# A Mamba-2 block with a ternary MLP: the weight setup moved into the main program, loaded in two column blocks, with matmuls on the idle TensorE

## The chip, the cores and the metric

The kernel runs on one core of a Trainium2 chip. The metric is the device time of one execution in microseconds (us); smaller is better.

## What is computed

The input is two sequences of 4096 rows of 512 numbers, f32. The reference normalises each row, runs a Mamba-2 layer on it and adds the result, then normalises again, runs an MLP with ternary weights and a low-rank part, and adds that. The change touches the first of these alone:

```python
zxbcdt = u @ in_proj_w.T                  # u: normalised rows, 512 -> 2320 columns
z = zxbcdt[..., :DIM_SSD]                 # 1024 columns
xBC = zxbcdt[..., DIM_SSD:DIM_SSD + CONV_DIM]   # 1280 columns: x, B, C
dt_raw = zxbcdt[..., DIM_SSD + CONV_DIM:]       # 16 columns, one for each head
xconv = conv_b + sum((conv_w[:, k] * xp[:, k:k + L, :] for k in range(DIM_CONV)))
xBC = jax.nn.silu(xconv)
dt = jax.nn.softplus(dt_raw + dt_bias)
A = -jnp.exp(A_log)
y = _ssd(xh, dt, A, Bm, Cm) + xh * D[:, None]   # chunked scan over 128 rows
y = y * jax.nn.silu(z)
```

## The kernel before

There are two programs one after the other: `phase1` (layer norm, input projection, convolution, scan, gating; it writes the gated rows to memory) and `phase2` (output projection and MLP). The change is in `phase1`.

`phase1` works in 32 units of 256 rows (`TOK`), two sequences in turn. Each engine has its own list of instructions, written out by hand, and they wait for each other by semaphores; `wait(eng, signal, unit, k)` waits until a signal has come k times in that unit. `over_units` runs `step` for every unit: the first two and the last two straight, the others in a loop. A step of TensorE does the scan of its unit and the projections of the next one, so the first unit's projections stand ahead of the steps, in a prologue (`u0 = Unit(0, 0)` on each engine).

Products of f32 precision are made of three matmuls in the faster reduced form (fp32r): each operand is split into a high part and a low part (`mm3`, L109). For the weights, `w_raw` is loaded from memory, ScalarE copies it to `w_hi` (L233) and VectorE subtracts to get `w_lo` (L251); for the normalised rows, TensorE transposes a chunk of 128 rows into the bank `ps_t` (L423), ScalarE writes `xnT_hi` (L620, `xn_high`) and VectorE `xnT_lo` (L787, `xn_low`). There is one such bank, so the second chunk's transposes wait until the first chunk's low part is done.

The weights' columns are z (0 to 1023), x, B and C (1024 to 2303) and dt (2304 to 2319). The prologue of TensorE uses them in this order: `project_x` five times, 24 matmuls each, then `project_dt` (L118, L119) with the 16 dt columns copied to `w_dt`, then `project_z` four times. The four banks `ps_x` are used in turn; the fifth `project_x` waits until ScalarE has read the first one (`raw_copy`, L638 and L648). VectorE's convolution (L843) reads what ScalarE copied.

In the kernel before, all of the setup is a block of its own ahead of this: the sync engine's queue (SP) issues the four weight rows blocks (L215), the constants, among them `cb` with 1280 single elements (L223), and last the first two x blocks (L227); ScalarE and VectorE split the whole weight; VectorE fills nine tiles (L239 to L247). The main block follows when every engine has left the first. There VectorE takes the row statistics (`statistics`, L764), GpSimd the root (`ln_root`, L125 and L127), VectorE normalises (L779). The tile `w_raw` is given back after the setup, and `x_tok`, `zs`, `e_buf` and others lie in its place.

The few lines that order the start of the main block on TensorE and VectorE:

```python
u0 = Unit(0, 0)                 # TensorE
for c in range(CH):
    transpose_xn(u0, c)
for i in range(PAIRS):
    project_x(u0, i)
project_dt(u0)

u0 = Unit(0, 0)                 # VectorE
statistics(u0)
normalise(u0)
for c in range(CH):
    xn_low(u0, c)
statistics(u0.ahead(1))
```

## Time and profile before

| | us |
|---|---|
| median of 3 runs | 3112.49 |
| lowest and highest run | 3112.22, 3114.61 |
| the profiled execution | 3108.97 |
| span of its trace | 3107.2 |

TensorE is busy for 3002.0 us of the span (97%), VectorE for 2212.1 (71%), ScalarE for 1726.2 (56%), GpSimd for 301.6 (10%). The mean granted TensorE clock is 0.987 of full speed. The page's chain of work that ended last reaches back over about half of the span, that is through the second program, and says nothing of the first.

In the rows below, times are from the span's start. PE is TensorE's matmuls, PEld its weight loads, DVE VectorE, ACT ScalarE, POOL GpSimd, SPq the queue of the sync engine. A matmul's row gives its duration with what it shares with its neighbours; how fast they follow each other is the stretch divided by their count. A row of busy time by stretch gives the stretch, its length, then busy time and count of PE, PEld, DVE, ACT and POOL, the granted clock of TensorE (1.00 for 2.4 GHz, 0.50 for 1.2 GHz), the busy share of the DMA engines and what they moved in GB/s; asked for one line, it gives PE and PEld alone.

### The profile page before, as it was taken

What the parts mean: (1) busy time and instruction counts of PE and PEld (TensorE: products, weight loads), DVE (VectorE), ACT (ScalarE), POOL (GpSimd) and SP (SyncE); (2) the same over time, 40 slices, a digit from 0 to 9 for tenths busy, and PEclk for the clock granted to TensorE, in tenths of its full rate; (3) what the DMA queues carried; (4) which work ended last, traced back from release to release, by engine and by line L of the source; (5) the groups of instructions that cost most, each with busy time, mean ns of one, the idle gap of its engine ahead of it and who ended that gap; (6) DMA issues with size and microseconds to landing.
All of it is one profiled execution on the core that took longest, in us unless ns stands there. A gap on an engine that the chain in (4) does not pass through costs nothing. (4 is left out here: it accounts for less than half of the span.)

```text
span 3107.2 us, 53975 instructions
## 1 busy us (share of the span) xinstructions
PE 3002.0 (97%) x18808; PEld 2590.1 (83%) x18808; DVE 2212.1 (71%) x4136; ACT 1726.2 (56%) x3515; POOL 301.6 (10%) x260
## 2 busy tenths in 40 slices
PE   5999999999999999999669999999999999999999
PEld 5888888888888888888448988988988988988988
DVE  5999999999999999999685545545545545545544
ACT  4888888788787888888533323323323323323323
POOL 0111111111111111111100000000000000000000
PEclk9999999999999999999789999999999999999999
DMA  3122122212212212211510110110110110111110
GB/s 111 55 89 96 60 84 95 81 62 95 95 55 89 95 56 87 95 67 70 183 65 31 52 54 30 51 52 29 54 54 27 54 46 35 54 43 38 54 40 15
DMA packets 64336, 201.90 MB, mean 65 GB/s; under 512 B 9536, under 2 KB 10944, under 8 KB 54992
## 3 DMA queue, kind: packets, MB, share of 16 engines
q1 hardware_dynamic: 64224, 200.74, 18.0%
q8 instruction: 29, 0.48, 0.1%
q14 instruction: 83, 0.68, 0.1%
HBM read 149.86 MB, written 50.86 MB: 65 GB/s over the span
## 5 line engine op out<-in xcount | busy, mean ns | idle before, releaser
L1388 PE MATMUL q<-x2T_hi,fc 128*128 128x256 f32 x2048 | 519.2, 287 | 1.6 <-DVE zl L1550 1.0
L1389 PE MATMUL q<-x2T_lo,fc 128*128 128x256 f32 x2048 | 507.8, 281 | 0.0
L1400 PE MATMUL q<-proj,r_hi 128*128 128x512 f32 x1024 | 407.1, 398 | 0.0
L1400 PE MATMUL q<-proj,r_lo 128*128 128x512 f32 x1024 | 404.9, 395 | 0.0
L843 DVE SCALAR_TENSOR_TENSOR acc<-raw,cw,acc 128x256 f32<-128x256 f32 x960 | 392.7, 476 | 9.3 <-ACT acc L648 9.3
L1388 PEld LDWEIGHTS q<-x2T_hi,fc 128*128 128x128 f32 x2048 | 387.9, 189 | 2.3 <-DVE zl L1550 1.4
L109 PE MATMUL ps_x<-xnT_hi,w_hi 128*128 128x256 f32 x1280 | 387.4, 303 | 1.4 <-DVE xnT_lo L787 1.4
L1389 PEld LDWEIGHTS q<-x2T_lo,fc 128*128 128x128 f32 x2048 | 388.3, 190 | 0.0
L689 ACT ACTIVATE e_buf<-e_buf,cum 128x128 f32<-128x128 f32 x1024 | 325.5, 393 | 65.4 <-DMA e_buf<-acs_dram 65.4
L109 PE MATMUL ps_x<-xnT_hi,w_lo 128*128 128x256 f32 x1280 | 360.5, 282 | 0.0
L109 PE MATMUL ps_x<-xnT_lo,w_hi 128*128 128x256 f32 x1280 | 360.2, 281 | 0.0
L1446 ACT ACTIVATE x2T_hi<-q 128x512 fp32r<-128x512 f32 x64 | 34.9, 596 | 565.1 <-PE q L1369 565.1
L1456 ACT ACTIVATE r<-q,sfc 128x256 f32<-128x256 f32 x512 | 214.7, 471 | 198.4 <-PE q L1390 195.6
L1557 DVE CAST r_hi<-r 128x512 fp32r<-128x512 f32 x256 | 109.4, 428 | 266.8 <-ACT r L1460 266.8
L532 PEld LDWEIGHTS ps_i<-xdt,e_buf 128*128 128x128 f32 x2048 | 248.9, 194 | 35.5 <-issue 18.4
L532 PE MATMUL ps_i<-xdt,e_buf 128*128 128x64 f32 x2048 | 251.9, 274 | 7.4 <-DVE e_buf L884 5.9
L109 PEld LDWEIGHTS ps_x<-xnT_hi,w_hi 128*128 128x128 f32 x1280 | 242.2, 189 | 17.0 <-issue 14.9
L109 PEld LDWEIGHTS ps_x<-xnT_lo,w_hi 128*128 128x128 f32 x1280 | 241.9, 189 | 15.1 <-issue 15.1
L109 PEld LDWEIGHTS ps_x<-xnT_hi,w_lo 128*128 128x128 f32 x1280 | 242.1, 189 | 0.0
L1400 PEld LDWEIGHTS q<-proj,r_lo 128*128 128x128 f32 x1024 | 192.2, 188 | 44.3
L1400 PEld LDWEIGHTS q<-proj,r_hi 128*128 128x128 f32 x1024 | 192.1, 188 | 43.8
L394 POOL TENSOR_TENSOR xd<-x_tok,d_b 128x1024 f32<-128x1024 f32 x64 | 188.1, 2939 | 407.2 <-DVE y L921 367.3
(173 smaller groups left out, 6408.4 us busy)
## 6 DMA issues: line engine op xcount, KB each, us to landing
e_buf<-acs_dram SPq DMA_DIRECT2D x64, 1024.0 KB, 6.0
gated_dram<-y SPq DMA_DIRECT2D x64, 512.0 KB, 2.9
y_in<-gated_dram SPq DMA_DIRECT2D x32, 1024.0 KB, 6.1
x_in<-x_dram SPq DMA_DIRECT2D x32, 512.0 KB, 4.8
x<-x_dram SPq DMA_DIRECT2D x32, 512.0 KB, 3.6
out_dram<-o_buf SPq DMA_DIRECT2D x64, 256.0 KB, 2.0
w_raw<-w_in_dram SPq DMA_DIRECT2D x4, 1160.0 KB, 8.9
fc_src<-w_fc_dram SPq DMA_DIRECT2D x4, 1024.0 KB, 7.7
```

The lines of the kernel that those rows point to most:

```text
L109: ins = pe.matmul(out, parts_l[a][k], parts_r[b][k], start=first and k == 0 and j == 0, stop=last and k == n - 1 and j == 2)
L394: pool.tensor_tensor(xd[:, :].rearrange("p (h d) -> p h d", d=HD), x_tok[:, u.b, c, :].rearrange("p (h d) -> p h d", d=HD), d_b[:, :].unsq ...
L532: ins = pe.matmul(ps_i[:, o:o + HD], e_buf[:, c, q, h, :], xdt[:, hh * HD:(hh + 1) * HD], start=True, stop=True)
L689: ins = act.activation(e_buf[:, c, q, h, :], e_buf[:, c, q, h, :], ACT.Relu, bias=cum[:, u.b, 0, c, head:head + 1], scale=-1.0)
L843: dve.scalar_tensor_tensor(acc[:, m, :], raw[:, m, tap:tap + TOK], cw[:, m, tap:tap + 1], acc[:, m, :], ALU.mult, ALU.add).then_inc(conv_s ...
L1388: pe.matmul(dst, w, xnT_hi[:, k, :], start=(k == 0), stop=False)
L1389: pe.matmul(dst, w, xnT_lo[:, k, :], start=False, stop=False)
L1400: ins = pe.matmul(ps_d[c][:, :], t[:, f, c * P:(c + 1) * P], proj[:, f, :], start=(f == 0 and t is r_hi), stop=(f == MF - 1 and t is r_lo))
L1446: act.activation(xnT_hi[:, :, c * P:(c + 1) * P], ps_t[c][:, :].rearrange("p (k t) -> p k t", k=KD), ACT.Copy).then_inc(xT_hi_ready.sem, 1)
L1456: ins = act.activation(r[:, i % 2, j, :], ps_u[i % 2][:, j * TOK:(j + 1) * TOK], ACT.Relu, scale=sfc[:, m:m + 1])
L1557: dve.tensor_copy(r_hi[:, 2 * i:2 * i + 2, :], r[:, i % 2]).then_inc(r_hi_ready.sem, 1)
```

## The change

The setup block is gone; its work stands in the main block, on each engine ahead of or between the steps of the prologue. The queue issues `ident`, the two x blocks, the four weight blocks with the columns from 1024 on (x, B, C and dt: 1296 columns), the other constants, and then the four weight blocks with the z columns (1024). ScalarE makes the high parts of the first column block, the xn high parts, then the high parts of the z block and the Exp of `neg_a`. VectorE fills its tiles, takes statistics and normalises, makes the low parts of the first column block, the dt columns, the xn low parts, then the low parts of the z block. Each user waits for its own part. TensorE, once `ones` and a fill of `xnT_lo` are there, runs `warm_up`: 76 matmuls with full and with tiled shapes into the `ps_x` banks, whose results nobody reads.

```diff
--- before.py
+++ after.py
@@ -193,12 +193,15 @@
         ps_y = [ps(f"ps_y{i}") for i in range(2)]
         ps_i = ps("ps_i")
-        w_load = [sem(f"w_load{k}") for k in range(KD)]
+        w_load = [[sem(f"w_load{part}{k}") for k in range(KD)] for part in "xz"]
         c_load = sem("c_load")
         w_hi_done = sem("w_hi_done")
         w_lo_done = sem("w_lo_done")
         setup = sem("setup")
         setup_act = sem("setup_act")
+        primed = sem("primed")
+        dt_cols_done = sem("dt_cols_done")
+        rate_ready = sem("rate_ready")
         bias_zeroed = sem("bias_zeroed")
@@ -207,57 +210,6 @@
         x_loaded = [sig(f"x_loaded{b}", 8) for b in range(2)]
         x_v = x.rearrange("b (i c p) d -> b i p c d", c=CH, p=P)
-
-        with nc.Block() as block:
-            @block.sync
-            def _(sp):
-                for k in range(KD):
-                    sp.dma_start(w_raw[:, k, :], w_in[k * P:(k + 1) * P, :]).then_inc(w_load[k], 16)
-                sp.dma_start(ident[:, :], ident_d).then_inc(c_load, 16)
...
-
-                for b in range(2):
-                    sp.dma_start(x_in[:, b, :, :], x_v[b, 0]).then_inc(x_loaded[b].sem, 16)
-
-            @block.scalar
-            def _(act):
-                for k in range(KD):
-                    act.wait_ge(w_load[k], 16)
-                    act.activation(w_hi[:, k, :], w_raw[:, k, :], ACT.Copy).then_inc(w_hi_done, 1)
-                act.wait_ge(c_load, 16 * 7)
-                act.activation(neg_a[:, 0, :], neg_a[:, 0, :], ACT.Exp).then_inc(setup_act, 1)
-
-            @block.vector
-            def _(dve):
-                dve.memset(state[:, :, :], 0.0).then_inc(setup, 1)
-                dve.memset(raw[:, :, 0:HIST], 0.0).then_inc(setup, 1)
-                dve.memset(hist[:, :, :, :], 0.0).then_inc(setup, 1)
...
-                dve.memset(bias_dt[:, :], 0.0).then_inc(bias_zeroed, 1)
-                dve.wait_ge(setup, 8)
-                for k in range(KD):
-                    dve.wait_ge(w_hi_done, k + 1)
-                    dve.tensor_tensor(w_lo[:, k, :], w_raw[:, k, :], w_hi[:, k, :].bitcast(F32),
-                                      ALU.subtract).then_inc(w_lo_done, 1)
-                dve.wait_ge(w_lo_done, KD)
-                dt_cols = slice(DT0, DT0 + HEADS)
-                dve.tensor_copy(w_dt[:, :, 0:HEADS], w_hi[:, :, dt_cols].bitcast(F32)).then_inc(setup, 1)
-                dve.tensor_copy(w_dt[:, :, LO:LO + HEADS], w_lo[:, :, dt_cols].bitcast(F32)
-                                ).then_inc(setup, 1)
-                dve.wait_ge(c_load, 16 * 7)
-                dve.wait_ge(setup_act, 1)
-                dve.tensor_scalar(neg_a[:, 0, :], neg_a[:, 0, :], -1.0, None, ALU.mult).then_inc(setup, 1)
         setup_stack.close()
@@ -368,6 +320,25 @@
                     spread_rows(u.ahead(1))
                     store(u, 1)
+                def load_weights(part, c0, c1):
+                    for k in range(KD):
+                        sp.dma_start(w_raw[:, k, c0:c1], w_in[k * P:(k + 1) * P, c0:c1]
+                                     ).then_inc(w_load[part][k], 16)
+
+                sp.dma_start(ident[:, :], ident_d).then_inc(c_load, 16)
+                for b in range(2):
+                    sp.dma_start(x_in[:, b, :, :], x_v[b, 0]).then_inc(x_loaded[b].sem, 16)
+                load_weights(0, X0, W_ALL)
+                sp.dma_start(tri[:, :], tri_d).then_inc(c_load, 16)
+                sp.dma_start(neg_a[:, 0, :], a_log.partition_broadcast(P)).then_inc(c_load, 16)
+                sp.wait_ge(bias_zeroed, 1)
+                sp.dma_start(bias_dt[0:HEADS, :], dt_bias.unsqueeze(1)).then_inc(c_load, 16)
+                sp.dma_start(d_b[:, :], d_skip.partition_broadcast(P)).then_inc(c_load, 16)
+                sp.dma_start(cw[:, :, :], conv_w.rearrange("(m p) k -> p m k", p=P)).then_inc(c_load, 16)
+                sp.dma_start(cb[:, :], conv_b.rearrange("(m p) -> p m", p=P),
+                             allow_slow_non_contiguous=True).then_inc(c_load, 16)
+                load_weights(1, Z0, X0)
+
                 spread_rows(Unit(0, 0))
                 over_units(sp, step)
                 for c in range(CH):
@@ -397,7 +368,9 @@
                             d_b[:, :].unsqueeze(2).to_broadcast([P, HEADS, HD]),
                             ALU.mult).then_inc(xd_ready.sem, 1)
+                pool.wait_ge(setup, 7)
                 ln_root(Unit(0, 0))
+                pool.wait_ge(c_load, 16 * 7)
                 ln_root(Unit(0, 1))
                 over_units(pool, step)
@@ -533,6 +506,33 @@
                                         xdt[:, hh * HD:(hh + 1) * HD], start=True, stop=True)
                     ins.then_inc(intra_ps.sem, 1)
+                def warm_up():
+                    pe.wait_ge(primed, 2)
+                    lo_flat = xnT_lo[:, :, :].rearrange("p k t -> p (k t)")
+                    full = lo_flat[:, 0:P]
+                    for j in range(16):
+                        pe.matmul(ps_x[j % 2][:, 0:256], full, lo_flat[:, 0:256], start=True, stop=True)
+                    for j in range(6):
+                        pe.matmul(ps_x[j % 2][:, 0:P], ones[:, :], ones[:, :], start=True, stop=True)
+                    for j in range(8):
+                        pe.matmul(ps_x[j % 2][:, 0:P], full, lo_flat[:, 0:P], start=True, stop=True)
+                    for j in range(6):
+                        for s in range(2):
+                            pe.matmul(ps_x[s][s * HD:(s + 1) * HD, 0:P], ones[:, s * HD:(s + 1) * HD],
+                                      ones[:, :], start=True, stop=True)
+                    for j in range(6):
+                        pe.matmul(ps_x[j % 2][0:HD, 0:P], ones[:, 0:HD], ones[:, :], start=True, stop=True)
+                    for j in range(6):
+                        for s in range(2):
+                            rows = slice(s * HD, (s + 1) * HD)
+                            pe.matmul(ps_x[s][:, 0:256], lo_flat[rows, 0:P], lo_flat[rows, 0:256],
+                                      start=True, stop=True)
+                    for j in range(4):
+                        for s in range(4):
+                            rows = slice(s * 32, (s + 1) * 32)
+                            pe.matmul(ps_x[s][:, 0:256], lo_flat[rows, 0:P], lo_flat[rows, 0:256],
+                                      start=True, stop=True)
+
                 def step(u):
                     n = u.ahead(1)
@@ -592,11 +592,17 @@
                     c_dot_b(n, 0)
                 u0 = Unit(0, 0)
+                warm_up()
+                pe.wait_ge(c_load, 16)
                 for c in range(CH):
                     transpose_xn(u0, c)
+                pe.wait_ge(w_lo_done, KD)
                 for i in range(PAIRS):
                     project_x(u0, i)
+                pe.wait_ge(dt_cols_done, 2)
                 project_dt(u0)
+                pe.wait_ge(w_lo_done, 2 * KD)
+                pe.wait_ge(c_load, 16 * 7)
                 for i in range(CH * G2):
                     project_z(u0, i)
                     if i == 1:
@@ -729,9 +735,18 @@
                         x_tok_copy(n, 3)
                         x_tok_copy(n, 4)
+                def high_part(part, c0, c1):
+                    for k in range(KD):
+                        act.wait_ge(w_load[part][k], 16)
+                        act.activation(w_hi[:, k, c0:c1], w_raw[:, k, c0:c1], ACT.Copy).then_inc(w_hi_done, 1)
+
                 u0 = Unit(0, 0)
+                high_part(0, X0, W_ALL)
                 for c in range(CH):
                     xn_high(u0, c)
+                high_part(1, Z0, X0)
+                act.wait_ge(c_load, 16 * 7)
+                act.activation(neg_a[:, 0, :], neg_a[:, 0, :], ACT.Exp).then_inc(setup_act, 1)
                 raw_copy(u0, 0)
                 for i in range(1, PAIRS):
                     raw_copy(u0, i)
@@ -980,11 +995,39 @@
                     add_state(u, 1, 1)
                     finish(u, 1)
+                def low_part(part, c0, c1):
+                    for k in range(KD):
+                        dve.wait_ge(w_hi_done, part * KD + k + 1)
+                        dve.tensor_tensor(w_lo[:, k, c0:c1], w_raw[:, k, c0:c1],
+                                          w_hi[:, k, c0:c1].bitcast(F32), ALU.subtract).then_inc(w_lo_done, 1)
+
                 u0 = Unit(0, 0)
+                dve.memset(ones[:, :], 1.0).then_inc(primed, 1)
+                dve.memset(xnT_lo[:, :, :].bitcast(F32), 1.0).then_inc(primed, 1)
+                dve.memset(eps_t[:, :], LN_EPS).then_inc(setup, 1)
+                dve.memset(power_t[:, :], -0.5).then_inc(setup, 1)
+                dve.memset(bias_dt[:, :], 0.0).then_inc(bias_zeroed, 1)
+                dve.memset(raw[:, :, 0:HIST], 0.0).then_inc(setup, 1)
+                dve.memset(hist[:, :, :, :], 0.0).then_inc(setup, 1)
+                dve.memset(vT[:, :], 0.0).then_inc(setup, 1)
+                dve.memset(w_dt[:, :, :].bitcast(F32), 0.0).then_inc(setup, 1)
+                dve.memset(state[:, :, :], 0.0).then_inc(setup, 1)
                 statistics(u0)
                 normalise(u0)
+                low_part(0, X0, W_ALL)
+                dve.wait_ge(setup, 7)
+                dve.wait_ge(w_lo_done, KD)
+                dt_cols = slice(DT0, DT0 + HEADS)
+                dve.tensor_copy(w_dt[:, :, 0:HEADS], w_hi[:, :, dt_cols].bitcast(F32)).then_inc(dt_cols_done, 1)
+                dve.tensor_copy(w_dt[:, :, LO:LO + HEADS], w_lo[:, :, dt_cols].bitcast(F32)
+                                ).then_inc(dt_cols_done, 1)
                 for c in range(CH):
                     xn_low(u0, c)
+                low_part(1, Z0, X0)
+                dve.wait_ge(c_load, 16 * 7)
+                dve.wait_ge(setup_act, 1)
+                dve.tensor_scalar(neg_a[:, 0, :], neg_a[:, 0, :], -1.0, None, ALU.mult).then_inc(rate_ready, 1)
+                dve.wait_ge(rate_ready, 1)
                 statistics(u0.ahead(1))
                 for i in range(PAIRS):
                     convolve(u0, i)
```

How the change moves instructions, at three places.

The queue of the sync engine, from the start of the program to the first transfer of the scan's rows, before:

```order
L215 DMA w_raw<-w_in_dram 128x2320 x4
L216 DMA ident<-ident_dram 128x128
L217 DMA tri<-tri_dram 128x128
L218 DMA neg_a<-a_log_dram 128x16
L220 DMA bias_dt<-dt_bias_dram 16x1 [waits bias_zeroed]
L221 DMA d_b<-d_skip_dram 128x16
L222 DMA cw<-conv_w_dram 128x10x4
L223 DMA cb<-conv_b_dram 128x10x1
L227 DMA x_in<-x_dram 128x2x512 x2
```

and in the change:

```order
L328 DMA ident<-ident_dram 128x128
L330 DMA x_in<-x_dram 128x2x512 x2
L325 DMA w_raw<-w_in_dram 128x1296 x4
L332 DMA tri<-tri_dram 128x128
L333 DMA neg_a<-a_log_dram 128x16
L335 DMA bias_dt<-dt_bias_dram 16x1 [waits bias_zeroed]
L336 DMA d_b<-d_skip_dram 128x16
L337 DMA cw<-conv_w_dram 128x10x4
L338 DMA cb<-conv_b_dram 128x10x1
L325 DMA w_raw<-w_in_dram 128x1024 x4
```

The x blocks moved from last to second, the weights are in two groups, and the second group is issued behind the constants.

VectorE, from its last fill to the first convolution, before:

```order
L251 TENSOR_TENSOR w_lo<-w_raw,w_hi 128x2320 [waits w_hi_done,setup]
L251 TENSOR_TENSOR w_lo<-w_raw,w_hi 128x2320 [waits w_hi_done] x3
L255 CAST w_dt<-w_hi 128x4x16 [waits w_lo_done]
L256 CAST w_dt<-w_lo 128x4x16
L260 TENSOR_SCALAR neg_a<-neg_a 128x16 [waits setup_act,c_load]
L211 UNCONDITIONAL_BRANCH
L750 UNCONDITIONAL_BRANCH [waits barrier_Pool_Activation_PE_DVE_SP_release]
L764 BN_STATS st<-x_in 128x6 [waits x_loaded0]
L764 BN_STATS st<-x_in 128x6
L767 MEMSET pace 128x1 [waits ln_step]
L769 BN_AGGR mv<-st 128x2 x2
L779 TENSOR_SCALAR xn<-x_in,mv,rstd 128x512 [waits rstd_ready]
```

and in the change, from its last fill on:

```order
L779 BN_STATS st<-x_in 128x6 [waits x_loaded0]
L779 BN_STATS st<-x_in 128x6
L782 MEMSET pace 128x1 [waits ln_step]
L784 BN_AGGR mv<-st 128x2 x2
L794 TENSOR_SCALAR xn<-x_in,mv,rstd 128x512 [waits rstd_ready]
L794 TENSOR_SCALAR xn<-x_in,mv,rstd 128x512
L1001 TENSOR_TENSOR w_lo<-w_raw,w_hi 128x1296 [waits w_hi_done] x4
L1021 CAST w_dt<-w_hi 128x4x16 [waits w_lo_done,setup]
L1022 CAST w_dt<-w_lo 128x4x16
L802 TENSOR_TENSOR xnT_lo<-ps_t,xnT_hi 128x4x128 [waits hi_ready] x2
L1001 TENSOR_TENSOR w_lo<-w_raw,w_hi 128x1024 [waits w_hi_done] x4
L1029 TENSOR_SCALAR neg_a<-neg_a 128x16 [waits setup_act,c_load]
```

The statistics and the normalising moved ahead of the low parts, the barrier between the blocks is gone, and the z block's low parts stand behind the xn low parts, ahead of the second unit's statistics.

TensorE in the change, from its start to the first projection (before, it starts with the transposes):

```order
L514 MATMUL ps_x<-xnT_lo 128x256 [waits primed]
L514 MATMUL ps_x<-xnT_lo 128x256 x15
L516 MATMUL ps_x<-ones 128x128 x6
L518 MATMUL ps_x<-xnT_lo 128x128 x8
L521 MATMUL ps_x<-ones 64x128 x12
L524 MATMUL ps_x<-ones 64x128 x6
L528 MATMUL ps_x<-xnT_lo 128x256 x12
L533 MATMUL ps_x<-xnT_lo 128x256 x16
L396 MATMUL ps_t<-ident,xn 128x128 [waits xn_ready,c_load]
L396 MATMUL ps_t<-ident,xn 128x128 x3
L396 MATMUL ps_t<-ident,xn 128x128 [waits lo_ready,xn_ready]
L396 MATMUL ps_t<-ident,xn 128x128 x3
L109 MATMUL ps_x<-xnT_hi,w_hi 128x256 [waits lo_ready,w_lo_done]
```

All of `warm_up` stands ahead of the first transposes.

## Rows read from the trace of the kernel before

**Rows 1.** Busy time by stretch, all engines.

```profile
0.00:28.47 28.47, 2.20 (x8) 1.43 (x8) 17.16 (x26) 11.13 (x8) 1.09 (x6) 1.00 0.60 210
28.47:57.00 28.53, 28.16 (x178) 25.65 (x178) 14.85 (x41) 13.65 (x25) 0.89 (x2) 1.00 0.00 1
...
118.00:1488.00 1370.00, 1350.58 (x8853) 1147.57 (x8851) 1284.24 (x2362) 1123.13 (x2368) 225.39 (x119) 1.00 0.22 81
```

**Rows 2.** Waits of TensorE, 0 to 76 us: total us, times, longest.

```profile
PE ps_t L423 <- DVE xn L779: 28.0, 2, 23.4
```

**Rows 3.** Timeline of SP's queue: start, duration, what, count.

```profile
0.75 2.08 SPq L215 DMA_DIRECT2D w_raw<-w_in_dram  x4
...
5.83 8.17 SPq L223 DMA_DIRECT2D cb<-conv_b_dram  x1
14.04 1.60 SPq L227 DMA_DIRECT2D x_in<-x_dram  x2
```

**Rows 4.** Timeline of VectorE, 0 to 21 us; idle time in brackets.

```profile
1.24 1.76 DVE L239 MEMSET state<- 128x2048 f32 x1 [1.24 <-PEq L1649]
...
16.79 2.58 DVE L251 TENSOR_TENSOR w_lo<-w_raw,w_hi 128x2320 fp32r<-128x2320 f32 x1 [0.24 <-ACT w_hi L233]
...
20.09 1.29 DVE L764 BATCH_NORM_STATS2 st<-x_in 128x6 f32<-128x512 f32 x2 [0.32 <-PEq L211]
```

**Rows 5.** Timeline of ScalarE: first and last of four high parts.

```profile
6.14 2.14 ACT L233 ACTIVATE w_hi<-w_raw 128x2320 fp32r<-128x2320 f32 x1 [4.12 <-DMA w_raw<-w_in_dram]
...
14.62 2.14 ACT L233 ACTIVATE w_hi<-w_raw 128x2320 fp32r<-128x2320 f32 x1 [0.68 <-DMA w_raw<-w_in_dram]
```

**Rows 6.** Busy time by stretch, 5 to 19 us, for its last column.

```profile
5.00:13.00 8.00, 0.00 (x0) 0.00 (x0) 4.42 (x2) 5.47 (x3) 0.00 (x0) 1.00 1.01 422
13.00:16.00 3.00, 0.00 (x0) 0.00 (x0) 2.76 (x2) 2.32 (x2) 0.00 (x0) 1.00 1.08 171
16.00:19.00 3.00, 0.00 (x0) 0.00 (x0) 2.76 (x2) 0.86 (x2) 0.00 (x0) 1.00 0.93 340
```

**Rows 7.** Timeline of all engines, 23 to 29 us, three of its rows.

```profile
23.35 1.12 PE L423 MATMUL ps_t<-ident,xn 128*128 128x128 f32 x4 [23.35 <-DVE xn L779]
...
25.13 0.69 DVE L787 TENSOR_TENSOR xnT_lo<-ps_t,xnT_hi 128x512 fp32r<-128x512 f32 x1 [1.38 <-ACT xnT_hi L620]
...
28.47 0.58 PE L109 MATMUL ps_x<-xnT_hi,w_hi 128*128 128x256 f32 x1 [1.41 <-DVE xnT_lo L787]
```

**Rows 8.** Busy time by stretch, x projections (line 109) alone.

```profile
28.47:31.60 3.13, 3.13 (x14) 3.13 (x15) 1.00 0.00 0
31.60:44.17 12.57, 12.57 (x108) 12.53 (x106) 1.00 0.01 1
```

**Rows 9.** Busy time by stretch around TensorE's next pause; timeline.

```profile
57.00:58.90 1.90, 0.00 (x0) 0.00 (x0) 0.00 (x0) 1.85 (x4) 0.00 (x0) 1.00 0.00 0
58.90:69.20 10.30, 6.38 (x28) 5.41 (x29) 3.42 (x10) 5.37 (x8) 0.00 (x0) 0.50 0.01 2
...
61.32 1.12 PE L423 MATMUL ps_t<-ident,xn 128*128 128x128 f32 x4 [4.68 <-DVE xn L779]
```

**Rows 10.** Timeline of TensorE, 65 to 71 us: f32 matmuls.

```profile
65.65 1.04 PE L463 MATMUL ps_x<-tri,a 128*16 128x128 f32 x4
...
69.66 0.38 PE L485 MATMUL ps_x<-ident,bcT 128*128 128x128 f32 x2
69.87 0.39 PE L500 MATMUL ps_y<-bcT 128*128 128x128 f32 x2
```

**Rows 11.** Waits of VectorE, 20 to 75 us, and timeline, all engines.

```profile
DVE acc L843 <- ACT acc L648: 6.3, 4, 4.7
...
34.62 2.47 DVE L843 SCALAR_TENSOR_TENSOR acc<-raw,cw,acc 128x256 f32<-128x256 f32 x6 [4.73 <-ACT acc L648]
...
48.66 0.47 DVE L794 TENSOR_SCALAR vT<-ps_x,bias_dt 48x256 f32<-48x256 f32 x1
...
50.69 0.38 PE L441 MATMUL ps_t<-ident,vT 128*128 128x128 f32 x2
```

13 lines of the change are left out of this document (removed).

## The prediction

> **What bounds the kernel now.** I read the busy time by stretch first. After 118 us the first program is a TensorE program: 1350.6 us busy of 1370 [rows 1]. Before 28.47 us TensorE does 2.2 us of work; what it waits for there is the first normalised rows, 23.4 us in one wait [rows 1, 2]. From 28.47 to 57.0 it is busy 28.2 of 28.5 us. So the 28.5 us ahead of the first projection are latency that nothing else fills, and everything later follows from TensorE's start. Nothing in the prologue behind that start is tied to absolute time: TensorE's next pause, 4.68 us up to 61.32 [rows 9], is for ScalarE's softplus, which in ScalarE's order stands behind the copies of the z banks. I take it that an earlier first projection moves the end by as much. I call the start of that projection T0; before it is 28.47.
>
> The rows of the queues then say what T0 is made of. The weights go out first, four pieces of 1160 KB; ScalarE starts on them at 6.14, 8.98, 11.80 and 14.62, so 2.83 us a piece, which is their bytes at 422 GB/s [rows 3, 5, 6]. The x rows are issued last, at 14.04, behind the issue of `cb`, which holds the queue 8.17 us [rows 3]. VectorE finishes the low parts and their two copies, then passes the end of the first block (0.32 us of wait) and only at 20.09 begins the row statistics [rows 4]. From there it is one chain: statistics, root on GpSimd, normalise, transpose, high, low, transpose, high, low, projection [rows 4, 5, 7].
>
> **The weights' side of T0 after the change.** Up to the last x piece the queue carries 64 (ident) + 2 × 512 (x) + 4 × 648 KB (1160 × 1296/2320) = 3680 KB in place of 4640; the 960 KB (983 kB) at 422 GB/s are 2.3 us, so this piece is there at 14.62 − 2.3 = 12.3. The x rows are now ahead: the first block is there after 576 KB where the first weight piece was after 1160, 1.4 us before 6.14, so at 4.7. VectorE's set-up runs to about 4.8 (it begins at 1.24; the added fill of `xnT_lo`, 1024 columns, costs 0.9 by the 1.76 of `state`'s 2048), so statistics to the first normalised rows take 5.0 + (23.35 − 20.09) = 8.3: under the weights, at no cost on the path. That is the main gain. It costs if the x rows land after 9.
>
> The last high part then runs 12.3 to 13.5 (2.14 × 1296/2320 = 1.20), the last low part to 15.0 (2.58 × 0.559 = 1.44), the two copies to 15.3. Now the first xn low part can run; before, from its start at 25.13 to the first projection at 28.47 went 3.34 us [rows 5, 7]. So **T0 = 15.3 + 3.3 = 18.65** if only the weights count: 9.8 us earlier.
>
> **The rehearsal's side of T0.** The transposes now queue behind the rehearsal on TensorE; from the first transpose to T0 went 28.47 − 23.35 = 5.1 us [rows 7], so the rehearsal decides if it ends after 13.5. It waits for two fills and starts near 2.3. Its price at the full rate: 256-column matmuls one per 0.116 us (108 in 12.57 us), an f32 128-column pass 0.11, two passes for a real f32 matmul [rows 8, 10]. 16 × 0.116 + 12 × 0.11 + 8 × 0.11 + 24 × 0.11 + 12 × 0.11 + 12 × 0.116 + 16 × 0.116 = 11.3 us. TensorE starts at the lower level: the first projections stand 0.22 us apart until 31.6 though the column reads 1.00 there, and that is the spacing of the stretch granted 0.50, 1.2 GHz [rows 8, 9, 10]. That stretch lasted 3.1 us at 28.47 and 5.3 us from 63.94 to 69.2, so half of it is added: 12.9 to 13.9, end at 15.2 to 16.2. This holds if the tiled shapes run one after another, as the nearest rows, matmuls of 16 columns, do (four passes in a row at 0.21) [rows 10]. No row has two matmuls on different parts of the array. If they ran fully side by side, pairs at half and fours at a quarter of that price, the work is 7.9 and the end at 11.8 to 12.8, below 13.5. The rows are nearer to the first, but they say nothing against the second; I take the middle, **14.0, so T0 = 19.1**, and keep 18.65 and 21.3 (16.2 + 5.1) as ends.
>
> The Trainium skill, page TensorEngine Tiling (Array Packing), section Overview under Key Properties, says that different tiles run their weight loads and matmuls in parallel, but that changing the tiling mode drains the engine. By its first half the end would be near 12.3 and T0 18.65; no run here shows either half.
>
> **Behind T0.** ScalarE and VectorE now have the z part (four pieces of 1024 columns) ahead of the first raw copy and convolution. The small constants, 2 us at 171 GB/s, and the z bytes, 5 us at 422, put the last z piece at 19.3; if `cb` holds the queue for the same 8.17 us, now to 5.83 + 1.60 + 8.17 = 15.6, and the first z piece takes the 5.4 us of the first weight piece, at 24.7 [rows 3, 5, 6]. ScalarE at 0.94 each is done by 22.2 (25.7). VectorE, free at 19.0, needs 4 × 1.14 + 0.2 + 1.6 (statistics of the second unit, formerly beside the first projections) and is free at 25.5; the first convolution would be ready at T0 + 6.15 = 25.25. It is 0.3 late, and 3.1 are free: VectorE waits 6.3 − 4.7 = 1.6 between later convolutions, and its dt step ends at 49.13, 1.56 ahead of the transpose that needs it [rows 11]. ScalarE must be through by 30.2: project_x(4) begins 24 × 0.116 before the 44.17 at which the x projections end, 12.9 after T0, and needs the first tap, 1.8 of work [rows 8]. With 0.94 for the last copy and 0.2 for the moved Exp, the z part costs nothing while it lands before 29.0. The z matmuls themselves come some 16.6 after T0. The split waits and the setup waits of GpSimd lie in these idle times: nothing.
>
> **The clock at T0.** Between rehearsal and T0 TensorE does only eight transposes in 5 us. Before, in the pause from 56.6, the clock fell to 0.50 at 58.9 although TensorE had been busy for 28 us [rows 1, 9]. So I expect a start at the lower level as before and no gain from the rehearsal; a start at full rate would give 14 × (0.22 − 0.116) = 1.5 us, a stretch of 5.3 instead of 3.1 would cost 1.1.
>
> **Sum.** −(28.47 − 19.1) = −9.4 us. The profiled execution took 3108.97 (span 3107.2), 3.5 under the median of the runs, so it becomes 3099.6 and the median of 3112.49 becomes **3103.1**. About 0.2%, 6.2 us, is what a measurement of this kernel can tell from no change.
>
> **The rivals.**
> - *The rehearsal keeps the clock up.* TensorE is at 2.4 GHz at T0: 1.5 us more, 3101.6. For it: the late end of the rehearsal shortens the pause. Against: the fall at 58.9 [rows 9].
> - *The rehearsal is late and the start is slow.* End at 16.2, T0 21.3, 5.3 us at the lower level: −7.2 + 1.1 = −6.1, 3106.4. For it: no row with side-by-side tiles.
> - *Smaller pieces come in turn.* The first weight piece took 5.39 us, 2.57 more than the spacing [rows 3, 5]. If each x piece paid that alone, the last lands 3 × 2.57 = 7.7 later, T0 26.4, 3110.5: no change. Against: before, four pieces stood 2.83 apart, so this lag overlaps. The Trainium skill, page DMA: Bandwidth & Descriptors, section Bandwidth, advises transfers of 1 MiB or more, which speaks against this split into 648 and 512 KB. The row nearest to it, the 512 KB x loads at 340 GB/s [rows 6], would cost 1.5 us on the x part.
> - *The z part blocks ScalarE: slower.* The raw copies stand behind the z high parts. If each z piece held the queue as `cb` did, 8.17 us, the last would be out at 15.6 + 33 = 48.6 at the earliest; from 29.0 on every us is TensorE's: 48.6 − 29.0 − 9.4 = +10.2, 3122.7. It breaks even at a landing of 38.4. Against: `cb` was issued until 14.0, just when the weights ahead of it were through, and the two x loads behind it took 1.6 [rows 3].
>
> **How the numbers follow.** Forecast 0.66; clock up 0.14; late and slow 0.12; in turn 0.04; z blocks 0.04. The range: below, T0 18.65 with a full-rate start, −11.3 or 3101.2, less the 3.5 by which one execution lay under the median, 3098; above, 3106.4 plus the 2.1 by which a run lay over it, 3108.5. Faster by over 0.2% are nine tenths of the forecast, all of the first rival and a third of the second: 0.77; slower is the last, 0.04; the rest is 0.19.
>
> **What would show it.** In the changed profile: statistics near 5; last x high part at 12.3; rehearsal from 2.3 to between 12 and 16; first projection at 19.1, at 0.21 us spacing for 3 to 5 us; the wait for ScalarE's softplus still there, 9.4 us earlier. Wrong if T0 is early but TensorE then waits in the x projections, if the loop's pace from 118 us on differs, or if the rehearsal ends after 17.

## The result, and the profile after

| | before | changed |
|---|---|---|
| median, us (5 runs each) | 3112.49 | 3098.79 |
| lowest and highest run | 3110.38, 3115.03 | 3097.13, 3107.07 |
| the profiled execution | 3108.97 | 3102.59 |
| span of its trace | 3107.2 | 3100.8 |

The changed kernel is faster: the ratio is 0.9961 with a 95% interval of 0.9946 to 0.9976, that is 13.7 us by the medians and 7.5 to 16.8 by the interval. The forecast was 9.4 us, 3103.1. The unaltered change was run five times more among the experiments (median 3098.65), and the kernel before 53 times more, on three sets with medians of 3110.74, 3109.74 and 3108.81. The mean of those 53 is 3109.9 and that of the ten runs of the change 3100.5, 9.4 apart. So the five runs shown of before lay 2 to 3 us high, and the medians show the gain a little too large.

In the trace, the first projection (T0) moved from 28.47 [rows 7] to 19.50. The queue of the sync engine (start, duration, what, count):

```profile
1.20 0.93 SPq L330 DMA_DIRECT2D x_in<-x_dram  x2
2.17 2.28 SPq L325 DMA_DIRECT2D w_raw<-w_in_dram  x4
...
7.00 3.78 SPq L338 DMA_DIRECT2D cb<-conv_b_dram  x1
10.82 5.19 SPq L325 DMA_DIRECT2D w_raw<-w_in_dram  x4
```

ScalarE, first and last high part of the x block, the last high part of the z block, the first raw copy:

```profile
8.45 1.29 ACT L741 ACTIVATE w_hi<-w_raw 128x1296 fp32r<-128x1296 f32 x1 [6.42 <-DMA w_raw<-w_in_dram]
...
13.39 1.28 ACT L741 ACTIVATE w_hi<-w_raw 128x1296 fp32r<-128x1296 f32 x1 [0.47 <-DMA w_raw<-w_in_dram]
22.21 1.06 ACT L741 ACTIVATE w_hi<-w_raw 128x1024 fp32r<-128x1024 f32 x1 [0.27 <-DMA w_raw<-w_in_dram]
...
24.99 0.60 ACT L644 ACTIVATE raw<-ps_x 128x512 f32<-128x512 f32 x1 [1.62 <-PE ps_x L109]
```

VectorE, in the same way:

```profile
5.57 1.29 DVE L779 BATCH_NORM_STATS2 st<-x_in 128x6 f32<-128x512 f32 x2 [0.70 <-DMA x_in<-x_dram]
...
14.70 1.51 DVE L1001 TENSOR_TENSOR w_lo<-w_raw,w_hi 128x1296 fp32r<-128x1296 f32 x1 [0.24 <-ACT w_hi L741]
...
16.53 0.69 DVE L802 TENSOR_TENSOR xnT_lo<-ps_t,xnT_hi 128x512 fp32r<-128x512 f32 x1
```

Read together they are the forecast's chain. The statistics begin at 5.57 instead of 20.09 [rows 4] and lie under the weights. What ends last ahead of the first xn low part is the x block's weights: last piece at 13.39, low part to 16.2, two copies, then the low part at 16.53 with no idle time before it. The z block is out of ScalarE's way at 23.3, and the first raw copy waits 1.62 us for TensorE, not for the weights.

TensorE's timeline, with the seven groups of the rehearsal first:

```profile
2.14 3.78 PE L514 MATMUL ps_x<-xnT_lo 128*128 128x256 f32 x16 [2.14 <-DVE xnT_lo L1006]
5.71 2.66 PE L516 MATMUL ps_x<-ones 128*128 128x128 f32 x12
8.13 1.09 PE L518 MATMUL ps_x<-xnT_lo 128*128 128x128 f32 x8
9.15 1.53 PE L521 MATMUL ps_x<-ones 128*64 128x128 f32 x24
10.51 1.47 PE L524 MATMUL ps_x<-ones 128*64 128x128 f32 x12
11.91 0.97 PE L528 MATMUL ps_x<-xnT_lo 64*128 64x256 f32 x12
12.82 0.75 PE L533 MATMUL ps_x<-xnT_lo 32*128 32x256 f32 x16
13.49 0.66 PE L396 MATMUL ps_t<-ident,xn 128*128 128x128 f32 x4
17.36 0.63 PE L396 MATMUL ps_t<-ident,xn 128*128 128x128 f32 x4 [3.21 <-DVE xnT_lo L802]
19.50 0.55 PE L109 MATMUL ps_x<-xnT_hi,w_hi 128*128 128x256 f32 x1 [1.50 <-DVE xnT_lo L802]
```

and busy time by stretch (the columns as in the rows of before):

```profile
13.50:18.20 4.70, 1.28 (x12) 0.83 (x8) 3.36 (x5) 1.83 (x3) 0.00 (x0) 1.00 0.81 230
18.20:25.00 6.80, 5.50 (x26) 5.54 (x27) 5.95 (x7) 4.65 (x7) 0.00 (x0) 0.51 0.38 149
25.00:36.30 11.30, 11.30 (x96) 11.30 (x96) 9.47 (x26) 8.99 (x16) 0.89 (x2) 0.99 0.01 1
```

The rehearsal ends at 13.5, transposes follow at half their former spacing (four in 0.66 us for 1.12 [rows 7]): the clock is at the full level, 2.4 GHz. Then TensorE idles 3.21 and 1.50 us, and from 18.2 the clock reads 0.51, that is mostly the level of 1.2 GHz, until 25.0. The first 26 projections run there, 5.5 us where 26 at 0.116 would take 3.0.

Behind this everything is shifted. The first scan matmul starts at 71.4 (before 78.6), 7.2 us earlier and not 9.0: 1.1 us go to the longer half-clock stretch behind T0 and most of the rest to the one at the softplus, where TensorE's stretch granted 0.50 also lasts 10.2 us but with its busy part 1.2 us longer (7.55 for 6.38).

Of these 7.2 us the span of the trace keeps only 6.4. The scan matmuls (count, shortest, median and longest in ns, first and last start), before and changed:

```profile
L510 PE MATMUL ps_y<-state,bcT x256: 590/592/1057, 78.6 to 1505.5; 128*128 128x512 f32 x128
L483 PE MATMUL ps_y<-state,bcT x256: 589/592/669, 71.4 to 1497.0; 128*128 128x512 f32 x128
```

From the first to the last of them went 1425.6 us for 1426.9, and from the last to the end of the trace 1603.8 for 1601.7. That last stretch, which the change does not touch and which is the second program in the main, took either 1600.9 to 1601.9 us (before and seven experiments) or 1603.4 to 1603.8 (the change, after_again and three more). So about 2 us of what the trace gains ahead of the scan are hidden by something that differs between executions; what it is isn't shown.

### The profile page after: what moved, and what is told of

It is laid out like the page before. It is cut to its first block and busy times, and to the rows that moved or that the text cites. A ratio compares the mean times of both kernels' runs of the same rounds, so it can differ in the third digit from the quotient of the medians.

```text
span 3100.8 us, 54184 instructions
## 1 busy us (share of the span) xinstructions
PE 3018.5 (97%) x18908; PEld 2608.5 (84%) x18908; DVE 2214.0 (71%) x4141; ACT 1725.9 (56%) x3519; POOL 300.3 (10%) x260
## 5 line engine op out<-in xcount | busy, mean ns | idle before, releaser
L505 PEld LDWEIGHTS ps_i<-xdt,e_buf 128*128 128x128 f32 x2048 | 248.7, 194 | 32.5 <-issue 18.0
L505 PE MATMUL ps_i<-xdt,e_buf 128*128 128x64 f32 x2048 | 251.0, 274 | 7.6 <-DVE e_buf L899 6.6
```

Of the source, the lines that this page charges most:

```text
L505: ins = pe.matmul(ps_i[:, o:o + HD], e_buf[:, c, q, h, :], xdt[:, hh * HD:(hh + 1) * HD], start=True, stop=True)
```

## The experiments

Theory A is that of the prediction: T0 sets the time, statistics under the weights and the column split make T0, and the rehearsal is hidden but loses its clock again. Theory B, its rival, is that the rehearsal's clock earns the gain or a good part of it. T0 and the start of the first scan matmul are those of each run's one trace; what the last column gains is handed on to the loop. Medians are of 5 to 10 runs; the ratio is that to the kernel before in the same set.

| run | median us | ratio, 95% interval | T0 | first scan matmul |
|---|---|---|---|---|
| before | 3108.8 to 3110.7 | | 28.5 | 78.6 |
| changed | 3098.79 | 0.9961 (0.9946 to 0.9976) | 19.5 | 71.4 |
| after_again | 3098.65 | 0.9962 (0.9948 to 0.9976) | 20.8 | 72.7 |
| no_rehearsal | 3101.45 | 0.9973 (0.9961 to 0.9984) | 20.8 | 72.6 |
| plain_rehearsal | 3099.44 | 0.9967 (0.9955 to 0.9979) | 20.3 | 72.2 |
| x_late | 3105.50 | 0.9988 (0.9979 to 0.9998) | 24.7 | 75.8 |
| one_block | 3108.98 | 0.9993 (0.9983 to 1.0002) | 26.3 | 77.0 |
| z_late | 3102.81 | 0.9975 (0.9966 to 0.9985) | 19.4 | 72.4 |
| double_rehearsal | 3104.25 | 0.9982 (0.9973 to 0.9992) | 26.0 | 74.7 |
| keep_warm | 3100.87 | 0.9964 (0.9950 to 0.9977) | 19.9 | 67.8 |
| keep_warm_all | 3099.60 | 0.9965 (0.9952 to 0.9979) | 19.9 | 66.0 |
| hold_loop | 3099.72 | 0.9970 (0.9958 to 0.9982) | 21.0 | 73.1 |
| best | 3092.52 | 0.9949 (0.9935 to 0.9962) | 17.8 | 63.9 |

**The change again (after_again).** No edit.

> The changed kernel unaltered, for more executions of it and of the kernel before. Theory A (the gain is the earlier first projection, T0 = 19.5 in place of 28.47, less about 1 us of longer half-clock running): 8 us less than before, so 3104, with single runs 2 to 5 us either way by how often the clock falls in the loop. Theory B (the gain is larger than what the prologue shows, some of it from later stages): again about 13 us less, 3099, and the trace shows where.

Measured: 3097.15 to 3107.02, median 3098.65. The mean is 10.3 below that of the kernel before in the same set, between the 8 of theory A and the 13 of theory B. T0 came 1.3 us later than in the first trace: 0.9 because the last x piece was at 14.26 in place of 13.39, and the rest because the second chunk's transposes ran at half the rate. The rehearsal ended at 12.5, the pause ahead of these transposes was 5.09 us, and the clock reads 0.51 from 16.2 on (timeline of TensorE):

```profile
18.23 1.09 PE L396 MATMUL ps_t<-ident,xn 128*128 128x128 f32 x4 [5.09 <-DVE xnT_lo L802]
```

So T0 itself differs by more than 1 us from one execution to another: 19.4 to 21.0 in the traces below that leave this part alone. The profiled execution was the slowest of its five, 3107.02, and its loop has four falls of the clock, one of 6.8 us; see hold_loop.

**Without the rehearsal (no_rehearsal).**

```diff
-                warm_up()
```

> The rehearsal is left out. Theory A (it is hidden, and its clock is lost in the pause ahead of T0): T0 at 19.5 to 20.1, the second chunk's transposes at the lower clock cost 0.4 us; x projections start 0.21 us apart as before; time within 2 us of the changed kernel. Theory B (the rehearsal earns part of the gain by the clock): 3 us or more slower than the changed kernel, with more matmuls at 0.21 us behind T0.

Measured: in this trace the last x piece comes at 14.24, as in after_again's, and T0 is the same 20.80, the first scan matmul 72.6 and 72.7. ScalarE and TensorE (timeline):

```profile
14.24 1.28 ACT L740 ACTIVATE w_hi<-w_raw 128x1296 fp32r<-128x1296 f32 x1 [0.54 <-DMA w_raw<-w_in_dram]
...
18.21 1.09 PE L396 MATMUL ps_t<-ident,xn 128*128 128x128 f32 x4 [8.98 <-DVE xnT_lo L801]
20.80 0.55 PE L109 MATMUL ps_x<-xnT_hi,w_hi 128*128 128x256 f32 x1 [1.50 <-DVE xnT_lo L801]
```

The second chunk's transposes take 1.09 us here, as in after_again's trace, which has the rehearsal; in the first trace of the change they took 0.63. So ahead of T0 the rehearsal gave 0.46 us in one trace and nothing in the other, and the projections start at the lower clock in all three. The mean of the seven runs, 3101.6, is 1.1 above that of the change, which the runs don't separate from nothing. Theory B falls: most of the gain is there without the rehearsal.

**Full shapes in place of tiled ones (plain_rehearsal).**

```diff
-                    for j in range(6):
...
+                    for j in range(44):
+                        pe.matmul(ps_x[j % 2][:, 0:256], full, lo_flat[:, 0:256], start=True, stop=True)
```

> The tiled shapes of the rehearsal (46 matmuls, 5 us) are replaced by 44 full 256-column matmuls of the same total time. Theory A (what the rehearsal does is time and clock alone, and both are lost by T0): rehearsal from 2.2 to 12 or 13.5, T0 at 19.5 to 20.9, time within 2 us of the changed kernel. Rival (having run the tiled shapes once is worth something to the program later): slower by more than 2 us.

Measured: rehearsal to 13.1, T0 20.3, 3096.44 to 3103.40. The tiled shapes show no worth of their own.

**The x rows behind the weights (x_late).**

```diff
-                for b in range(2):
-                    sp.dma_start(x_in[:, b, :, :], x_v[b, 0]).then_inc(x_loaded[b].sem, 16)
                 load_weights(0, X0, W_ALL)
+                for b in range(2):
+                    sp.dma_start(x_in[:, b, :, :], x_v[b, 0]).then_inc(x_loaded[b].sem, 16)
```

> The first two x blocks are issued behind the x part of the weights. Theory A (statistics and normalising under the weights are the main gain): first weight piece about 2.5 us earlier, x rows at 12, statistics 12.2 to 13.8, normalised rows at 16, and VectorE's low parts of the weights, which stand behind them, end at 22; T0 near 25.5, 6 us later, and the time 6 us above the changed kernel. Rival (the column split is the main gain): T0 moves by less than 2 us.

Measured: T0 24.7, 5.2 later than in the first trace of the change and 3.9 later than in after_again's; the mean of ten runs, 3105.9, is 5.4 above the change's. VectorE:

```profile
11.60 1.29 DVE L779 BATCH_NORM_STATS2 st<-x_in 128x6 f32<-128x512 f32 x2 [6.72 <-DMA x_in<-x_dram]
...
15.24 5.76 DVE L1001 TENSOR_TENSOR w_lo<-w_raw,w_hi 128x1296 fp32r<-128x1296 f32 x4
...
21.32 0.68 DVE L802 TENSOR_TENSOR xnT_lo<-ps_t,xnT_hi 128x512 fp32r<-128x512 f32 x1
```

All four low parts stand behind the statistics: by the means, the order on the queue is worth more than half of the gain.

**One column block (one_block).**

```diff
-                load_weights(0, X0, W_ALL)
+                load_weights(0, Z0, W_ALL)
...
-                high_part(0, X0, W_ALL)
+                high_part(0, Z0, W_ALL)
...
-                low_part(0, X0, W_ALL)
+                low_part(0, Z0, W_ALL)
```

(the calls for the z part are left out, and TensorE waits for one set of low parts in place of two).

> The weights are loaded and split in one block of 2320 columns; all else as in the change. Theory A: the last weight piece lands 4.9 us later (2048 KB at 422 GB/s), last high part 1.0 and last low part 1.2 longer: T0 near 26.5, 7 us later, and 6 to 7 us above the changed kernel, since the z part no longer stands ahead of the first convolution. Rival (one block suits the queue better and the split gains little): T0 moves by less than 2 us.

Measured: T0 26.3, mean 3107.9, 7.4 above the change: with the last piece of 2320 columns at 17.85 (ScalarE's timeline, below) nearly the whole gain is gone, though the rows are early.

```profile
17.85 2.14 ACT L740 ACTIVATE w_hi<-w_raw 128x2320 fp32r<-128x2320 f32 x1 [0.73 <-DMA w_raw<-w_in_dram]
```

The two losses are not to be added: together they exceed the whole gain. Each of the two parts alone leaves T0 at 24.7 or 26.3, since the other then ends last.

**A late z part (z_late).**

```diff
+                wait(sp, lo_ready, Unit(0, 0), CH)
                 load_weights(1, Z0, X0)
```

> The z part is issued only when the second xn low part is done (19.4 us), so its last piece lands near 28 in place of 22. Theory A (up to 29 TensorE does not see it, and VectorE has 3.1 us of idle time behind): first raw copy at 29, first convolution at 31 to 32, 5 us late, TensorE's transposes of dt 2 us late: 1 to 3 us above the changed kernel. Rival (each us that z lands later is paid): 6 us.

Measured: mean of ten runs 3102.3, 1.8 above the change, which the runs don't separate from nothing; the transposes of dt start 1.6 us later (44.4 for 42.8). VectorE:

```profile
25.16 4.94 DVE L1002 TENSOR_TENSOR w_lo<-w_raw,w_hi 128x1024 fp32r<-128x1024 f32 x4 [5.86 <-ACT w_hi L742]
...
31.70 11.95 DVE L859 SCALAR_TENSOR_TENSOR acc<-raw,cw,acc 128x256 f32<-128x256 f32 x30
```

The convolutions start 5.1 us late and then run without the gaps that they had. So the slack behind T0 that the prediction counted is there, and it takes up most of a z part whose last piece lands 5.6 us late (27.8 for 22.2).

**The rehearsal twice (double_rehearsal).**

```diff
                 warm_up()
+                warm_up()
```

> The rehearsal runs twice. Theory A (it ended at 13.5, just where it begins to decide): end at 21 to 22, T0 at 25.5 to 26.5, 6 to 7 us later, of which up to 2.7 come back if the clock is still full at T0; 4 to 7 us above the changed kernel. Rival (T0 does not hang on it): no change.

Measured: TensorE's timeline:

```profile
21.05 0.75 PE L533 MATMUL ps_x<-xnT_lo 32*128 32x256 f32 x16
21.73 0.66 PE L396 MATMUL ps_t<-ident,xn 128*128 128x128 f32 x4
23.89 0.63 PE L396 MATMUL ps_t<-ident,xn 128*128 128x128 f32 x4 [1.50 <-DVE xnT_lo L803]
26.02 0.36 PE L109 MATMUL ps_x<-xnT_hi,w_hi 128*128 128x256 f32 x1 [1.50 <-DVE xnT_lo L803]
26.21 0.28 PE L109 MATMUL ps_x<-xnT_lo,w_hi 128*128 128x256 f32 x1
```

T0 is 6.5 us later, but the projections stand 0.12 us apart from the first: with two pauses of 1.5 us the clock stayed up, with one of 3.2 and one of 1.5 it did not. The first scan matmul is 3.3 later and the mean, 3104.1, 3.6 above the change: 6.5 lost and some 3 given back. The rehearsal does decide once it ends after the weights, and its clock is worth something once the pauses are short.

**TensorE kept busy (keep_warm, keep_warm_all).**

```diff
+                def hold(bank, n):
+                    for _ in range(n):
+                        pe.matmul(bank[:, 0:P], ones[:, :], ones[:, :], start=True, stop=True)
...
                     transpose_xn(u0, c)
+                    hold(ps_x[3], (14, 6)[c])
```

and for the second also, ahead of and between the transposes of the second unit:

```diff
+                x_free(u0, ("cum", 0))
+                hold(x_bank(u0, ("cum", 0)), 20)
                 for c in range(CH):
                     transpose_xn(u0.ahead(1), c)
+                    if c == 0:
+                        hold(x_bank(u0, ("cum", 0)), 6)
```

> 14 and 6 f32 matmuls fill TensorE's two pauses (3.2 and 1.5 us) between the rehearsal and T0. Theory A: the clock that the rehearsal raised at 7.9 now stays at 1.00 through T0, T0 stays at 19.5 (at most 0.3 later), the x projections run 0.12 us apart from the first on: about 2.5 us less than the changed kernel. Rival (the clock falls at 18.2 for another reason than the pause, or the first projections wait for ScalarE's z parts instead): no gain.

> As the run with filled pauses ahead of T0, and 20 and 6 f32 matmuls in the pauses of 4.7 and 1.5 us at ScalarE's softplus. Theory A: no fall of the clock at 52; the stretch from the second chunk's transposes to the first step, 5.3 us at half clock, takes 2.6 less: 5 us less than the changed kernel in all. Rival (behind the softplus ScalarE and the row transfers set the pace, not TensorE): the first step's first projection starts earlier, but the first scan starts when it did, and no more than the 2.5 us of the first two pauses is gained.

Measured: with the first two pauses filled the clock is full through T0 and 121 matmuls stand in the 14.3 us behind it (busy time by stretch, keep_warm):

```profile
12.60:19.90 7.30, 5.78 (x53) 5.44 (x49) 5.29 (x7) 3.99 (x5) 0.00 (x0) 1.00 0.90 211
19.90:34.20 14.30, 14.30 (x121) 14.30 (x122) 13.78 (x29) 11.73 (x21) 1.10 (x2) 1.00 0.11 45
```

The first scan matmul starts at 67.8, and at 66.0 with all four filled: 3.6 and 5.4 us ahead of the change, so the pace behind the softplus is TensorE's, against the rival. The times don't show it: means of 3099.5 and 3098.8 for 3100.5, 1.0 and 1.7 less where 2.5 and 5 were expected, and less than the runs can tell from nothing. In these two traces the loop lost 4.2 and 1.8 us of what was gained ahead of it: from the first to the last scan matmul went 1429.7 and 1427.4 us, for 1425.6 in the change. The next run is about what makes the loop differ.

**The loop (hold_loop).** In the loop TensorE waits up to 1 us for VectorE ahead of the first state matmul, 12.1 us in 13 times. One such wait of the changed kernel (timeline), and busy time by stretch around it:

```profile
441.07 1.56 PE L492 MATMUL ps_y<-xdd,b_tok 128*128 128x512 f32 x2 [0.98 <-DVE y L908]
```

```profile
438.00:441.44 3.44, 2.46 (x18) 2.16 (x18) 3.44 (x10) 3.39 (x10) 0.00 (x0) 1.00 0.00 0
441.44:444.85 3.41, 3.41 (x14) 2.73 (x13) 3.41 (x7) 2.75 (x4) 0.00 (x0) 0.53 0.00 0
```

Right behind the wait the clock goes to the lower level for 3.4 us. The first trace of the change has three such falls in the loop and that of the kernel before one, all behind this wait. That of after_again has four: three behind this wait, and one of 6.8 us behind a wait elsewhere, for VectorE to finish `e_buf`, the tile that the matmuls of L505 read (timeline, busy time by stretch):

```profile
1359.12 2.00 PE L505 MATMUL ps_i<-xdt,e_buf 128*128 128x64 f32 x16 [0.94 <-DVE e_buf L899]
```

```profile
1361.00:1367.80 6.80, 5.82 (x22) 4.67 (x21) 6.80 (x13) 3.12 (x5) 0.00 (x0) 0.51 0.00 0
```

The trace of no_rehearsal has the same 13 waits, 12.0 us, and no fall in the loop. So a wait of this kind stands ahead of every fall, but most such waits have none behind them.

```diff
+                    if u.b == 0 and not isinstance(u.n, int):
+                        x_free(n, ("x", 4))
+                        hold(x_bank(n, ("x", 4)), 3)
                     new_state(u, 0, 0)
```

> The changed kernel with three f32 matmuls (0.67 us) ahead of the first state matmul in the loop's units of the first sequence, where TensorE waits 0.7 to 1.0 us for VectorE. Theory (each fall of the clock in the loop starts in that wait, costs 1 to 2.5 us, and their number makes the runs differ): no fall between 80 and 1478 us, units of the first sequence 46.4 to 47.1 throughout, runs within 3 us of each other and a median 1 to 4 us under the changed kernel's mean of 3100.5. Rival (the falls have another cause): as many as before, and the matmuls cost up to 0.3 us for each of 14 units, 4 us more.

Measured: no fall from 80 to 1478 us, and the waits of the loop (waits of TensorE, 110 to 1480 us):

```profile
PE ps_t L396 <- DVE xn L801: 4.5, 13, 0.4
PE ps_y L492 <- DVE y L915: 2.4, 10, 0.3
PE ps_i L505 <- DVE e_buf L906: 2.0, 2, 1.2
```

The units of the first sequence that had the wait took 46.2 to 47.0 us (from their first scan matmul to the next unit's), except two of 47.8 and 48.2. In these TensorE waited 0.84 and 1.18 us for `e_buf`, and no fall followed. In the first trace of the change the three units with a fall took 47.8 to 47.9 and the other ten 46.4 to 46.9. So a fall costs about 1 us, the three matmuls cost nothing that shows where they replace the wait, and the wait for `e_buf` is a second thing that makes executions differ.

The runs lie within 2.9 us, 3098.05 to 3100.99, for 9.9 us of the change's ten, and no run is above 3101. But the ten runs of keep_warm and keep_warm_all, without these matmuls in the loop, stay below 3101.3 too, so the spread of so few runs doesn't show by itself that the falls made the longest times. The median did not fall, 3099.72, and two units were longer than 47.1, so these parts of the expectation missed. This trace has its last x piece at 14.4 and T0 at 21.0, 1.5 later than the change's first.

**All together, and the second x block later (best).** The edits of keep_warm_all and hold_loop, and

```diff
-                for b in range(2):
-                    sp.dma_start(x_in[:, b, :, :], x_v[b, 0]).then_inc(x_loaded[b].sem, 16)
-                load_weights(0, X0, W_ALL)
+                load_x(0)
+                load_weights(0, X0, W_ALL)
+                load_x(1)
```

> All three together: TensorE kept busy in the four pauses of the prologue, the three matmuls in the loop, and the second x block issued behind the x part of the weights in place of ahead of it. Theory A: last high part of the first block 1.2 us earlier, T0 at 18.2 to 19.0, the first scan's off-diagonal matmul at 65 (66.1 in the run with filled pauses, 71.5 in the changed kernel), and the time 3093 to 3096, below both kernels. Rival (the second x block is needed sooner than thought, or the matmuls in the loop cost time): not below the run with filled pauses, 3099.

Measured: 3091.49 to 3093.85, median 3092.52, ratio to the kernel before 0.9949 (0.9935 to 0.9962): under every run of the change, and a little under the 3093 to 3096 expected. ScalarE and TensorE (timeline):

```profile
11.60 1.29 ACT L756 ACTIVATE w_hi<-w_raw 128x1296 fp32r<-128x1296 f32 x1 [0.28 <-DMA w_raw<-w_in_dram]
...
16.09 1.50 PE L541 MATMUL ps_x<-ones 128*128 128x128 f32 x12
17.76 0.36 PE L109 MATMUL ps_x<-xnT_hi,w_hi 128*128 128x256 f32 x1 [0.16 <-DVE xnT_lo L817]
```

The last x piece is 1.8 us earlier than in the change's first trace, T0 1.7, and the first scan matmul 7.5. From the first to the last scan matmul went 1423.3 us, 2.3 less, without a fall of the clock up to 1470. How the gain of the times divides among the three edits isn't told apart.

## Where the prediction held and where it missed, step by step

- *What bounds the kernel.* Right. T0 carried through: the first scan matmul came 7.2 us earlier in the trace, no new wait of TensorE stands between, and the clock took the other 1.8.
- *The weights' side of T0.* The chain was right, its durations short. Forecast 18.65, measured 19.50: the last x piece came at 13.39 and not at 12.3 (at 12.9 to 14.4 in the other traces with this order on the queue), the high part took 1.28 for 1.20 and the last low part 1.51 for 1.44; the second transposes, 0.63 for 1.09 at the higher clock, gave some of it back. The term that was off is the landing of the weights, taken from the bytes left out at the rate of the row of 5 to 13 us. Most of it is in the first piece, 8.45 where that reckoning gives 7.6, three gaps of 1.57 ahead of 12.3; it differs from one execution to another, 8.1 to 9.3, and why isn't shown.
- *Statistics under the weights, split in two.* Right in place; x_late and one_block give what each is worth, 5.4 and 7.4 us.
- *The rehearsal's side.* The end, 13.5 (12.0 to 12.7 in other traces with the same rehearsal), lies near the 14.0 taken between the bounds, but the forecast that this side decides, T0 = 19.1 by it, missed: the weights ended last. The middle was a compromise and no mechanism. The tiles ran fully side by side (below), and the half-clock part was 5.8 us, above the 5.3 of the bound: 2.3 + 7.9 + 2.9 gives 13.1, and the changes of tile shape, at each of which the next matmul started 0.20 us after the last one in place of 0.11, most of the rest. The Trainium skill's statement in TensorEngine Tiling (Array Packing), Key Properties under Tiling Modes, that different tiles run in parallel, is borne out by the rows.
- *Behind T0.* Right: no wait for the z part, and z_late shows the slack. The fear that `cb` holds the queue for 8.17 us again was too much, it held it for 3.78; but the z pieces behind it held it for 5.19.
- *The clock at T0.* Right in kind: the clock fell in the pause and the start was at the lower level. The size was the upper bound: 5.5 us of half clock in place of 3.1, so 1.1 us lost, which the sum had left at nothing; 0.7 more went at the softplus, where the sum expected no change.
- *Smaller pieces.* The rival did not come: the four pieces of 648 KB arrive 1.65 us apart (8.45 to 13.39), 403 GB/s, little under the 422 of the pieces of 1160 KB [rows 6]. The advice of the Trainium skill, DMA: Bandwidth & Descriptors, Bandwidth, to use transfers of 1 MiB or more would have spoken against the split; in one queue, with the pieces behind each other, the trace shows a loss of 5%.
- *The sum.* The forecast of 3103.1 lies 4.3 above the median, inside its range of 3098.0 to 3108.5. That its 9.4 us equal the 9.4 between the means of all runs is luck in part. T0 was taken from the side that didn't decide, the weights' side was put 0.85 too early, and the 1.8 us that the clock took back stood in the sum at nothing. By the traces the first scan matmul gained 7.2 and the loop 1.3, and the stretch behind the loop was 2.1 longer; with that stretch the same, the traces would give 8.5, an estimate from these three numbers. Why both traces of the change have the longer stretch isn't shown.

## What to carry to other kernels

Where every engine waits in a setup block, ask which bytes the first matmul needs and send those alone ahead, the operand with the longest chain behind it first; here the order on the queue and the split were each worth more than half of the gain because either alone leaves the other ending last. Warming TensorE up ahead of its work is lost if a pause lies between: fill the pauses, or leave it out. When single executions differ by as much as the effect, look for what makes them differ; here one source was a wait of 1 us in the loop, which three matmuls filled, and at least two more remain: a wait for `e_buf`, and the stretch behind the loop.

## What was not expected of the hardware

- A wait of 0.98 us in a TensorE stream that is otherwise without a gap was followed by 3.4 us at the lower clock, in 3, 1 and 3 of 13 units in the traces of the change, before and after_again, and in none of 13 in that of no_rehearsal. With these waits cut to 0.3 us or less there was no fall, though two waits of 0.84 and 1.18 us elsewhere were left.
- Tiles side by side: 24 f32 passes on two alternating 64-column tiles took 1.36 us, 0.057 each, and 12 on one such tile 1.40, 0.117 each, so two column tiles do run at once. Row tiles do too: 12 matmuls of 64 rows took 0.91 us, 0.076 each, and 16 of 32 rows 0.67, 0.042 each, where the full shape takes 0.116. These short rows hold two gaps of 0.20 and 0.22 us, ahead of their first and second pair or four; behind them, by the single starts in the trace, pairs follow each other 0.12 us apart and fours 0.12, so two and four run in the time of one.
- Eight fp32r matmuls with 128 moving columns took 1.02 us with the gap ahead of the next shape, and within the row they start 0.11 us apart: half the columns save next to nothing against the 0.116 of those with 256.
